# Stores of normalised rows moved from ScalarE's DMA queue to SyncE's, ahead of the expert weights

## What was changed

In `moe_route`, SyncE issues the four stores right after the row loads and small tables, each after waits for the normalised rows of its group, then the weights of the first four experts; it also takes over the final wait for the stores. ScalarE issues no transfer any more.

```diff
@@ block.sync
                     for dst, src in small:
                         sp.dma_start(dst, src).then_inc(t["r_loaded"], 16)
+            for g in range(NGROUP):
+                sp.wait_ge(t["act_normed"], len(BY_ACT) * (g + 1))
+                sp.wait_ge(t["pool_normed"], len(BY_POOL) * (g + 1))
+                sp.dma_start(token_major(normed_d[g * GT * P:(g + 1) * GT * P, :]), normed[:, g, :, :]).then_inc(rows_stored[g], 16)
             for e in range(E // 2):
                 load_expert(nc, sp, w, w_all, b_all, big, e)
+            for g in range(NGROUP):
+                sp.wait_ge(rows_stored[g], 16)
@@ block.scalar
-            def store_normed(g):
-                act.wait_ge(t["act_normed"], len(BY_ACT) * (g + 1))
-                act.wait_ge(t["pool_normed"], len(BY_POOL) * (g + 1))
-                act.dma_start(token_major(normed_d[g * GT * P:(g + 1) * GT * P, :]), normed[:, g, :, :]).then_inc(rows_stored[g], 16)
-
             for g in range(NGROUP):
                 act.wait_ge(t["rstd_ready"], 2 * g + 2)
                 for q in BY_ACT:
@@
                 if g:
                     take_transposed(2 * g - 2)
-                store_normed(g)
                 if g:
                     take_transposed(2 * g - 1)
@@
-            for g in range(NGROUP):
-                act.wait_ge(rows_stored[g], 16)
```

## The computation

```python
x = x + 0.5 * ffn0(layernorm(x))         # spectral mix
x = x + attention(layernorm(x))          # 16 heads
x = x + 0.5 * ffn0(layernorm(x))
x = x + 0.5 * experts(layernorm(x))      # first expert stage
x = x + mamba(layernorm(x))              # selective scan
x = x + 0.5 * experts(layernorm(x))      # second expert stage

def experts(x):                           # E = 8, TOP_K = 2, D = 256, H = 512
    logits = xt @ gate_w.T + gate_b
    top_v, top_i = jax.lax.top_k(logits, TOP_K)
    h0 = jnp.einsum('td,ehd->eth', xt, w0) + b0[:, None, :]
    h1 = jnp.einsum('td,ehd->eth', xt, w1) + b1[:, None, :]
    act = h0 * jax.nn.silu(h1)
    out_all = jnp.einsum('eth,edh->etd', act, w2) + b2[:, None, :]
    ...
    w = jax.nn.softmax(top_v, axis=-1)[:, :, None]
    out = (w * sel).sum(axis=1)
```

## Where the time went without the edit

| | before |
|---|---|
| median time | 3300.95 us |
| profiled execution, its own time | 3302.49 us |
| span of the profile | 3300.7 us |
| mean granted TensorE clock | 0.907 |
| busy share: PE / DVE / ACT / POOL | 81% / 62% / 39% / 37% |
| first expert stage: row loads issued from, last slot table computed by | 867.03 us, about 955 us |
| second expert stage: row loads issued from | 2724.70 us |
| DMA queue of SyncE (q1) | 111.75 MB, 13.5% of 16 engines |
| DMA queue of ScalarE (q10) | 12.85 MB, 1.2% of 16 engines |
| store of a group: size, median from issue to landing | 1024 KB, 21.8 us |
| weights of an expert: size, median from issue to landing | 1536 KB, 18.3 us |
| biases of an expert: size, median from issue to landing | 640 KB, 19.7 us |

### One profiled run, no edit

One profiled execution on the slowest core, in us unless ns is written; L12 is line 12 of the kernel. 1 busy time (PEld: TensorE's weight loads), 2 busy tenths in 40 slices (PEclk: granted clock), 3 DMA queues, 4 the chain that ended last, 5 costly groups with the idle time before them and its releaser, 6 DMA issues. The chain is left out here.

```text
span 3300.7 us, 33565 instructions
## 1 busy us (share of the span) xinstructions
PE 2685.8 (81%) x10168; PEld 1331.2 (40%) x10168; DVE 2060.1 (62%) x2761; ACT 1275.5 (39%) x2148; POOL 1228.3 (37%) x725
## 2 busy tenths in 40 slices
PE   5888888988369999947787888888888674899994
PEld 3333333433235555523333343433334232455552
DVE  3777777776342232215989889898989984222224
ACT  1454444455122222225545454555555423222221
POOL 2121222211315555502534444443433642455552
PEclk8898999989669999968999999999999896899997
DMA  4433123330441111120000000000000005311114
GB/s 89 52 46 50 30 44 47 40 46 8 177 177 44 44 45 44 41 84 19 0 20 7 19 7 19 25 0 25 0 7 7 0 12 220 144 44 44 45 44 171
DMA packets 109534, 163.91 MB, mean 50 GB/s; under 512 B 16340, under 2 KB 90964, under 8 KB 107220
## 3 DMA queue, kind: packets, MB, share of 16 engines
q1 hardware_dynamic: 81144, 111.75, 13.5%
q0 software_dynamic: 13632, 37.24, 3.7%
q10 hardware_dynamic: 14592, 12.85, 1.2%
HBM read 96.78 MB, written 39.58 MB: 41 GB/s over the span
## 5 line engine op out<-in xcount | busy, mean ns | idle before, releaser
L867 POOL TENSOR_TENSOR mamba_drive<-mamba_dtx,mamba_b_bc 128x1280 f32<-128x1280 f32 x128 | 461.2, 3603 | 681.3 <-ACT mamba_b_bc L957 656.0
L993 DVE TENSOR_TENSOR_SCAN mamba_state<-mamba_decay,mamba_drive 128x2048 f32<-128x2048 f32 x128 | 575.0, 4493 | 71.5 <-POOL mamba_drive L867 38.8
L1670 PE MATMUL moe_h<-moe_w_all,moe_xs_t 128*128 x1136 | 538.7, 597 | 0.0
L1180 PE MATMUL mamba_ya<-mamba_state,mamba_ident 128*128 128x512 f32 x1024 | 483.1, 616 | 0.9 <-PEq L63 0.9
L454 DVE TENSOR_REDUCE att_negmax<-att_ring 128x1 f32<-128x512 f32 x512 | 347.3, 688 | 158.6 <-PE att_ring L582 146.6
L949 ACT ACTIVATE mamba_decay<-mamba_padded,mamba_a_neg 128x511 f32<-128x511 f32 x512 | 327.3, 712 | 142.9 <-DVE mamba_state L993 142.4
L402 ACT ACTIVATE att_probs<-att_st 128x512 f32<-128x512 f32 x512 | 288.4, 598 | 240.9 <-PE att_st L607 121.0
L1600 POOL TENSOR_TENSOR moe_hid<-moe_up,moe_sil 128x512 f32<-128x512 f32 x142 | 179.0, 1261 | 344.3 <-issue 314.8
L1180 PEld LDWEIGHTS mamba_ya<-mamba_state,mamba_ident 128*128 128x128 f32 x1024 | 202.7, 198 | 233.3 <-issue 226.1
L999 DVE TENSOR_TENSOR mamba_state<-mamba_state,mamba_cb 128x2048 f32<-128x2048 f32 x128 | 289.6, 2263 | 9.9 <-PE mamba_cb L1107 9.9
L1687 PE MATMUL moe_opx<-moe_w_all,moe_hid_t 128*128 x1136 | 282.2, 391 | 1.5 <-ACT moe_hid_t L1620 1.5
(11 more groups left out here) (238 smaller groups left out, 3695.4 us busy)
## 6 DMA issues: line engine op xcount, KB each, us to landing
moe_w_all<-in_w_all SPq DMA_DIRECT2D x16, 1536.0 KB, 18.3
att_q<-att_part SPq DMA_DIRECT2D x96, 128.0 KB, 4.5
att_k<-att_part SPq DMA_DIRECT2D x96, 128.0 KB, 4.9
moe_b_all<-in_b_all SPq DMA_DIRECT2D x16, 640.0 KB, 19.7
moe_x_rows<-x_rows SPq DMA_DIRECT2D x8, 1024.0 KB, 9.1
normed_rows<-moe_w_all ACTq DMA_DIRECT2D x8, 1024.0 KB, 21.8
mamba_expert_rows<-pair_rows SPq DMA_DIRECT2D x16, 512.0 KB, 4.7
moe_pair<-pair_rows SPq DMA_DIRECT2D x8, 1024.0 KB, 13.0
```

The costliest lines, as they stand in the source:

```text
L867: nc.gpsimd.tensor_tensor(drive[:, m % 2, :, 0:TP], source["dtx"][:, :, 0:TP], over_blocks(b_bc[:, m % 2, :], TP), ALU.mult).then_inc(t["d ...
L993: nc.vector.tensor_tensor_scan(flat(state[:, n % NSLOT, :, :]), flat(decay[:, n % 2, :, :]), flat(drive[:, n % 2, :, :]), 0.0, ALU.mult, A ...
L1180: last = nc.tensor.matmul(ya_banks[i], ident[:, :], state[:, n % NSLOT, i, :], start=False, stop=end_group)
L1670: last = nc.tensor.matmul(out[:, i % 2, :], xs_t[:, i % 2, c, :], w_all[:, bass.ds(e * WE + at + c * HID, HID)], start=(c == 0), stop=(c = ...
```

## On the chip

Run time stayed within half a per cent, down by 0.49%.

The change makes the kernel faster: 3285.76 us (median of 10 runs, 3274.17 to 3292.0) against 3299.46 us (median of 10 runs of the kernel before, 3292.66 to 3309.82). The ratio is 0.9951, with a 95% interval of 0.9934 to 0.9968, which is 11 to 22 us less. The profiled execution took 3286.94 us, its span 3285.1 us.

The account below looks back on a forecast made before the run. The prediction took ScalarE, held by the third store's issue in each routing, as the bound, with GpSimd next. Savings of about 8.7 us and 8 us, 16.7 us in all, gave 3284.5 us, with a range of 3280 to 3291 us.

Parts of the forecast that it names:

- a full queue: Routing, ScalarE's third store issue: earlier stores share DMA engines with the weights, so it holds 9.28 and 8.01 us.
- The sum: Both routings: about 8.7 us saved in the first stage and 8 us in the second, 16.7 us in all.
- the first stage's saving: First-stage routing: the second gate product starts near 907.5 instead of 916.22, saving about 8.7 us.
- the next limit: First-stage routing: GpSimd normalises until 903.37, then the last transposes and copies take some 3 us.
- TensorE's clock: Gate products: clock rises from 0.50 to 0.89 only from 910 on; earlier work may lose 1 to 3 us a stage.
- a small gain: Gate products: the first may gain a little, as it now follows the transposes closely; no size given.
- the other issues: Routing, stores other than the third: issues of about 0.4 us, too small to count.
- when the weights land: First stage: four experts, about 8.9 MB, issued near 904, take 21 us at 419 GB/s and land near 926.
- The slower side: Expert stages: weights drain at less than a third of that rate, experts wait over 20 us a stage, about 3325 us; chance 0.02.

## Review

### Why the prediction was right

**The main cause.** The kernel became faster because ScalarE is no longer held while it issues a store of normalised rows. Before, the third of four stores held it for 9.28 us in the first expert stage and 8.01 us in the second (and the fourth for 1.66 us there), while TensorE and VectorE waited for its copies. The part of an expert stage that sorts the tokens, the routing, fell from 86.3 to 76.4 us and from 84.6 to 75.5 us. Either half of the change brings this alone. With ScalarE as the issuer but the weights behind the stores the kernel took 3281.55 us (ratio 0.9934 to the kernel before), its first routing 76.6 us and the longest issue 0.40 us. With SyncE as the issuer but the weights first it took 3282.95 us (0.9935) and its first routing 75.7 us, although issues were held for up to 14.45 us: SyncE computes nothing, so that costs nothing.

**Why the issue was held.** The prediction read it as a full queue whose stores drain slowly beside the weights. The runs bear out that the weights and the earlier stores are what holds it. With the weights behind the stores a store took 5.4 us to land instead of 21.8, and no issue was held. The number of pieces counts too: four 1 MB stores in a row, each of 1024 pieces of 1 KB, took 0.40, 0.59, 3.98 and 2.65 us to issue; with the last three in 128 pieces of 8 KB, no issue took over 0.75 us. In the run with four stores of 1 KB pieces the holds ended when 2585 to 2738 packets were left in the queue, one for each piece and 16 more for each store. But a queue with room for so many pieces is not the whole account of the hold that mattered. In the first stage of the kernel before, both earlier stores were still under way at the third issue, 15 us after the first. With 2516 packets in the queue, its own included, the third store was held for 9.28 us, and the fourth, with 2659, was not (0.38 us). At the third issue 5.1 MB of SyncE's loads were still to move, at the fourth 0.05 MB. How the weights lower the room stays open.

**The sum.** It had 8.7 us for the first stage and 8 us for the second, 16.7 us. The traces show 9.9 and 9.1 us. The measured total, 0.9951 or about 16 us (11 to 22), agrees with either. The predicted time of 3284.5 us stands 1.3 us from the measured median, and that closeness is in part luck. It started from a median of 3300.95 us, where ten runs gave 3299.46; the routing saved 2.4 us more than forecast, while the other parts of the profiled span were 3.5 us longer; and single executions of the changed kernel lie between 3274.17 and 3292.0 us.

**The step that was mis-sized: the first stage's saving.** The prediction named GpSimd as the next limit, until 903.37, with "some 3 us" of transposes and copies behind it. That adds up to 906.4 and a saving of 9.8 us; it wrote 907.5 and 8.7 us. The trace shows 3.3 us from GpSimd's end (905.29) to the second gate product (908.62), which came 39.2 us after the first row load instead of 49.2. Nor was GpSimd quite the last in the changed kernel: its tiles were ready at 905.29, and TensorE's last transposes started at 905.77, behind a copy of ScalarE that itself had waited for the first gate product. With SyncE's stores behind the weights GpSimd was the last, and TensorE waited 1.57 us for it:

```profile
903.54 3.63 POOL L1366 TENSOR_SCALAR moe_w_all<-moe_x_rows,moe_ln_mv,moe_ln_rstd 128x256 f32<-128x256 f32 x3
...
907.26 2.03 PE L1507 MATMUL moe_tp<-moe_ident,moe_w_all 128*128 128x128 f32 x16 [1.57 <-POOL moe_w_all L1366]
```

**The step that was off: TensorE's clock.** The prediction allowed a loss of 1 to 3 us a stage, in case the earlier work met the low clock, and named a small gain as the other way. The small gain came in the first stage. Before, TensorE had stood still for 8.51 us ahead of the first gate product:

```profile
908.39 3.64 PE L1517 MATMUL moe_lp<-moe_w_all,moe_gate_w 128*32 128x512 f32 x16 [8.51 <-ACT moe_w_all L1370]
```

Its sixteen matmuls took 3.64 us at a granted clock of 0.50 (1.2 GHz). Afterwards TensorE came from transposes straight into them, and they took 2.68 us at a mean granted clock of 0.70. Of the 9.9 us, 9.0 had been gained when the first gate product started and 0.9 more when the second did. In the second stage TensorE came from transposes as well, and the matmuls took 3.58 against 3.64 us, so following closely is not enough for the higher clock. With the weights behind ScalarE's stores, with SyncE's stores behind the weights, and with stores in 8 KB pieces the same product took 2.89, 1.92 and 3.57 us in the first stage, and the routings took 76.6, 75.7 and 76.4 us.

**The step that was left out: the fourth store.** The prediction called the other issues about 0.4 us and too small to count. The fourth of the second stage took 1.66 us:

```profile
2767.36 1.66 ACTq L1375 DMA_DIRECT2D normed_rows<-moe_w_all  x1
```

The further microsecond of the second stage (9.1 less 8.01) stands beside this hold: the stretch between the two gate products fell from 8.77 to 7.78 us.

**The step that was mis-sized: when the weights land.** The forecast was near 926, 59 us after the first row load; the last of them landed near 932.6, 63.2 us after it. They weren't issued late: 36.4 us after the first row load (905.77 less 869.39), where 37 was forecast. But the last store's 1 MB went out in the same stretch, and from 905.77 to 932 the engines moved 380 GB/s at a share of 0.98 instead of the 419 that the prediction had taken, so it took 27 us instead of 21. It had no effect, as the tables were ready only at 945.8. The slower side, weights that come too late, was 13 us of slack away.

**What the single times hide.** Besides the kernels before and after, three variants were profiled: ScalarE's stores with the weights behind them, SyncE's stores behind the weights, and stores in 8 KB pieces. In this order the five needed 867.0, 869.4, 863.0, 871.5 and 860.3 us to the start of the first routing, with the same instructions in all. From the first tables to the second routing it was 1771.1 to 1773.7 us, and from the second tables to the end 490.2 to 491.3 us. The four kernels in which ScalarE is never held need 75.7 to 76.6 us for the first routing and 75.5 to 76.2 us for the second. So the differences among their profiled spans (3285.1, 3279.8, 3286.5 and 3274.2 us) lie almost wholly in parts that none of them touches, and their times don't rank them.

### What to carry to other kernels

Issuing a DMA is instruction time of the engine that issues it, and it can be 0.4 or 9 us: look at the longest issue of a line, not at the median, and let an engine that computes on the critical chain issue only where its queue is sure to have room. Many short pieces in a queue bring the hold on, so a layout with long contiguous runs is a third cure beside another issuer and another order. Where the hold falls counts as well. With three extra stores behind the first one, ScalarE was held for 7.28 us, mostly while it would have waited for the next rows anyway; the second group's normalisation started 2.5 us late (23.8 against 21.3 us after the first row load), and by the first gate product only 0.4 us of that was left. The routing was as short as without the holds (76.2 us against 76.4 in the changed kernel, one run each, the gate product in 1.92 us instead of 2.68), while 9.28 us at the third store cost all of it.

### What the runs showed of the hardware

The length of the pieces changed how fast a store drains beside another queue's load: with the weights in the way as before, 1 MB in 8 KB pieces landed in 10.3 us, in 1 KB pieces in 21.8 us. The Trainium skill, "DMA: Bandwidth & Descriptors", section "Queues, rings and completion order", says that each DMA engine takes turns between the queues that have work and changes over only after a whole packet. A queue whose packets carry more bytes then gets more of an engine; the two landing times agree with that in direction, and no run here shows the turns themselves.

The same page, section "Issuing engines are not separate DMA queues", says that work started by different engines runs on the same sixteen DMA engines, and that the time to initiate a DMA "is usually small relative to the DMA itself". In the changed kernel the traces agree (0.36 us to issue, 4.4 to 7.9 us to land). For the third store of the kernel before they don't: 9.28 us to issue and 20.2 us from issue to landing.
